# Gated attention: scores as one fp32 matmul per block on a quarter of TensorE's rows, in place of two bf16 matmuls on split operands

**Profiler page.** One profiled execution on the slowest core, in us unless ns is written; L12 is line 12 of the kernel. 1 busy time (PEld: TensorE's weight loads), 2 busy tenths in 40 slices (PEclk: granted clock), 3 DMA queues, 4 the chain that ended last, 5 costly groups with the idle time before them and its releaser, 6 DMA issues. The chain is left out here.

```text
span 2773.8 us, 25677 instructions; the slowest of 8 cores (2751.7 to 2773.8 us)
## 1 busy us (share of the span) xinstructions
PE 1975.3 (71%) x8934; PEld 760.2 (27%) x8934; DVE 2013.9 (73%) x1658; ACT 1071.9 (39%) x1403; POOL 1508.9 (54%) x722
## 2 busy tenths in 40 slices
PE   7864326666666666666666657583999999999998
PEld 3321101111111111111111112341443333357776
DVE  2897979999999999999999955794356665214443
ACT  3755644443444443444443411001114445324443
POOL 0388549999999999999999940042220000000000
PEclk9987655666565666565666669796679999869999
DMA  2234495633526171716344046964000000000000
GB/s 68 96 129 146 148 261 143 157 103 111 141 70 167 54 206 35 205 50 158 102 115 136 16 136 190 177 78 39 0 1 1 1 1 1 0 0 1 7 7 12
DMA packets 118093, 240.65 MB, mean 87 GB/s; under 512 B 44128, under 2 KB 49296, under 8 KB 117584
## 3 DMA queue, kind: packets, MB, share of 16 engines
q1 hardware_dynamic: 117968, 239.03, 33.1%
HBM read 167.98 MB, written 71.01 MB: 86 GB/s over the span
## 5 line engine op out<-in xcount | busy, mean ns | idle before, releaser
L721 POOL TENSOR_TENSOR b_inp<-ahead_room,b_b_row 128x1024 f32<-128x1024 f32 x384 | 895.8, 2371 | 13.2 <-DMA b_b_row<-row_scratch 13.2
L845 PE MATMUL b_p_y<-b_hc,kept_ident 64*64 64x512 f32 x3072 | 664.2, 952 | 255.3 <-POOL b_hc L733 255.3
L756 ACT ACTIVATE b_p_decay<-ahead_room,ahead_a_neg 128x1024 f32<-128x1024 f32 x384 | 429.3, 1118 | 691.9 <-DVE b_hid L797 691.9
L797 DVE TENSOR_TENSOR_SCAN b_hid<-b_p_decay,b_carry,b_inp 128x1024 f32<-128x1024 f32 x288 | 667.9, 2340 | 35.5 <-ACT b_p_decay L756 26.0
L733 POOL TENSOR_TENSOR b_hc<-b_hid,b_c_row 128x1024 f32<-128x1024 f32 x144 | 340.8, 2367 | 0.0
L807 DVE TENSOR_TENSOR b_hc<-b_hid,b_p_c 128x1024 f32<-128x1024 f32 x240 | 287.3, 1197 | 28.0 <-issue 24.2
L828 PE MATMUL b_p_c<-ahead_c_split,b_sel 48*64 48x512 bf16 x960 | 139.6, 566 | 224.9 <-DVE b_hc L807 194.6
L845 PEld LDWEIGHTS b_p_y<-b_hc,kept_ident 64*64 64x64 f32 x3072 | 143.3, 192 | 552.4 <-POOL b_hc L733 455.0
L797 DVE TENSOR_TENSOR_SCAN b_hid<-b_p_decay,b_inp 128x1024 f32<-128x1024 f32 x96 | 217.1, 2280 | 29.2 <-ACT b_p_decay L756 14.3
L1556 DVE TENSOR_REDUCE g_part_max<-g_p_s 128x1 f32<-128x1024 f32 x128 | 155.3, 1221 | 97.8 <-PE g_p_s L1663 96.8
L1912 DVE TENSOR_REDUCE h_part_max<-h_p_s 128x1 f32<-128x1024 f32 x64 | 78.4, 1224 | 179.2 <-PE h_p_s L2018 179.2
(11 more groups left out here) (210 smaller groups left out, 2748.8 us busy)
## 6 DMA issues: line engine op xcount, KB each, us to landing
b_b_row<-row_scratch SPq DMA_DIRECT2D x128, 512.0 KB, 8.5
b_c_row<-row_scratch SPq DMA_DIRECT2D x48, 512.0 KB, 6.6
xs_scratch<-a_xs SPq DMA_DIRECT2D x16, 768.0 KB, 5.9
dt_scratch<-a_dt SPq DMA_DIRECT2D x16, 768.0 KB, 6.2
dtx_scratch<-a_dtx SPq DMA_DIRECT2D x16, 768.0 KB, 6.9
ahead_room<-dt_scratch SPq DMA_DIRECT2D x24, 512.0 KB, 4.3
ahead_room<-dtx_scratch SPq DMA_DIRECT2D x24, 512.0 KB, 6.2
ahead_room<-xs_scratch SPq DMA_DIRECT2D x24, 512.0 KB, 7.0
```

The costliest lines, as they stand in the source:

```text
L721: pool.tensor_tensor(inp[:, u % NU, :], dtx[:, g % 2, :], b_row[:, n, :], ALU.mult).then_inc(s["input"], 1)
L756: act.activation(p_decay[:, u % ND, :], dt[:, g % 2, :], ACT.Exp, scale=a_neg[:, g % EB, n:n + 1]).then_inc(s["decay"], 1)
L797: dve.tensor_tensor_scan(hid[:, u % NH, :], p_decay[:, u % ND, :], inp[:, u % NU, :], start, ALU.mult, ALU.add).then_inc(s["scan"], 1)
L845: mm = pe.matmul(p_y[half(j), i, :], ident[half(i), half(i)], hc[half(i), u % NY, m * TT:(m + 1) * TT], start=False, stop=last)
```

**Timings so far.**

| | value |
|---|---|
| median time (3 runs) | 2770.17 us (2764.72 to 2785.61) |
| profiled execution, its own time | 2775.69 us |
| its span, slowest core | 2773.8 us (cores 2751.7 to 2773.8) |
| gated attention (scores and what surrounds them) | about 1960 to 2400 us of the span |
| TensorE busy over the span | 1975.3 us (71%) |
| VectorE busy | 2013.9 us (73%) |
| ScalarE busy | 1071.9 us (39%) |
| GpSimd busy | 1508.9 us (54%) |

**Computes.**

```python
def _L2_conv_ref(x, Wq, Wk, Wv, Wout):
    q = jnp.einsum('oc,bchw->bohw', Wq, x)
    k = jnp.einsum('oc,bchw->bohw', Wk, x)
    v = jnp.einsum('oc,bchw->bohw', Wv, x)
    B, Ci, H, W = k.shape
    kf = k.reshape(B, Ci, H * W)
    vf = v.reshape(B, Ci, H * W)
    beta = jnp.einsum('bchw,bcL->bLhw', q, kf)
    beta = jax.nn.softmax(beta, axis=1)
    out = jnp.einsum('bLhw,bcL->bchw', beta, vf)
    att = jax.nn.sigmoid(jnp.einsum('oc,bchw->bohw', Wout, out))
    return att * x + x
```

**Patch.** q and k are no longer split. The projection weights are repeated in four groups of 32 columns (before: three), so q and k come out in fp32, repeated in the four quarters of the 128 partitions, and ScalarE copies each once to SBUF (q_rows, k_rows). A block of scores is one fp32 matmul over the 24 rows (25 with the row of negative maxima) of one quarter; the two blocks of a slot use two quarters, and successive slots alternate between quarters 0, 1 and quarters 2, 3. The row of ones that goes with the maxima comes into k_rows through the bias of ScalarE's copy. The maxima stay in fp32: one copy on VectorE instead of four operations, one store, and four loads, one for each quarter. The split on VectorE and GpSimd (eight tiles) goes.

```diff
-            for t in range(NT):
-
-
-                pool.wait_ge(s["rest"], t + 1)
-                freed(pool, s["split"], t, 2)
-                pool.tensor_tensor(rest[:, t % 2, 1, :], raw[:, t % 2, 1, :], k_hhh[0:R3, t * TT:(t + 1) * TT],
-                                   ALU.subtract).then_inc(s["rest_k"], 1)
...
+        def quarter(key, j, rows):
+            first = DP * (at[key] % 2 * 2 + j)
+            return slice(first, first + rows)
+
...
                 hold(sp, s["sp_go"], s["max_st"], (t + 1) * 16)
-                sp.dma_start(second[R3:R3 + 3, 0, t * TT:(t + 1) * TT], rowmax_d[:, t * TT:(t + 1) * TT]
-                             ).then_inc(s["max_row"], 16)
+                for r in range(G):
+                    sp.dma_start(q_rows[DP * r + D:DP * r + D + 1, t * TT:(t + 1) * TT], rowmax_d[:, t * TT:(t + 1) * TT]
+                                 ).then_inc(s["max_row"], 16)
...
-                both = slot(("qk", t))[0:R3, :]
-                freed(act, s["rest"], t, 2)
-                act.activation(q_high[:, t % 2, :], both[:, 0:TT], ACT.Copy)
-                act.activation(k_hhh[0:R3, cols], both[:, TT:], ACT.Copy).then_inc(s["high"], 1)
-                freed(act, s["split"], t, 2)
-                act.activation(raw[:, t % 2, :, :], both.rearrange("p (i t) -> p i t", i=2), ACT.Copy
+                if t == 0:
+                    act.wait_ge(s["den_sel"], 1 + G)
+                act.activation(q_rows[:, cols], slot(("qk", t))[:, 0:TT], ACT.Copy)
+                act.activation(k_rows[:, cols], slot(("qk", t))[:, TT:], ACT.Identity, bias=den_sel[:, 0:1]
                                ).then_inc(s["emptied_by_act"], 1)
...
-            def split(t):
-                if t < NT:
-                    cols = slice(t * TT, (t + 1) * TT)
-                    dve.wait_ge(s["emptied_by_act"], count(("qk", t)))
...
-                high, middle, low = (max_t[:, t % 2, i, :] for i in range(3))
-                dve.tensor_copy(high, p_m[0:QB, 0:128]).then_inc(s["max_step"], 1)
...
+                dve.tensor_copy(max_t[:, t % 2, :], p_m[0:QB, 0:128]).then_inc(s["max_t"], 1)
...
                 if k < MAX_T and i == 0:
 
-                    pe.wait_ge(s["ones"], 1)
-                    pe.wait_ge(s["split"], 2 * h + 2)
+                    pe.wait_ge(s["emptied_by_act"], count(("qk", 2 * h + 1)))
                     pe.sem_inc(s["pe_go"], 1)
-                rows = slice(i * 128, (i + 1) * 128)
                 for j in range(2):
-                    c = slice(h * PAIR + j * TT, h * PAIR + (j + 1) * TT)
-                    to = slot(key)[:, j * TT:(j + 1) * TT]
-                    pe.matmul(to, second[0:R3, 0, rows], k_hhh[0:R3, c], start=True, stop=False)
-                    mm = pe.matmul(to, q_hmh[:, rows], second[0:R3, 1, c], start=False, stop=True)
+                    r = quarter(key, j, D)
+                    mm = pe.matmul(slot(key)[:, j * TT:(j + 1) * TT], q_rows[r, i * 128:(i + 1) * 128],
+                                   k_rows[r, h * PAIR + j * TT:h * PAIR + (j + 1) * TT], start=True, stop=True)
                 mm.then_inc(s["filled"], 1)
...
                 for j in range(2):
-                    k = slice((2 * u + j) * 128, (2 * u + j + 1) * 128)
-                    to = slot(key)[:, j * TT:(j + 1) * TT]
-                    pe.matmul(to, k_hhh[0:R3 + 3, k], second[0:R3 + 3, 0, c], start=True, stop=False)
-                    mm = pe.matmul(to, second[0:R3, 1, k], q_hmh[:, c], start=False, stop=True)
+                    r = quarter(key, j, D + 1)
+                    mm = pe.matmul(slot(key)[:, j * TT:(j + 1) * TT], k_rows[r, (2 * u + j) * 128:(2 * u + j + 1) * 128],
+                                   q_rows[r, c], start=True, stop=True)
                 mm.then_inc(s["filled"], 1)
...
-        self.g_wq, self.g_wk = sb("g_wq", [128, 2, 96]), sb("g_wk", [128, 2, 96])
+        self.g_wq, self.g_wk = sb("g_wq", [128, 2, 128]), sb("g_wk", [128, 2, 128])
...
-        for g in range(3):
+        for g in range(4):
             by_channel(self.g_wq, v["wqt"], slice(32 * g, 32 * g + n))
             by_channel(self.g_wk, v["wkt"], slice(32 * g, 32 * g + n))
```

More of the change, by code:

```diff
@@ L1331, in gated_attention @@
     DP = 32
-    R3 = 3 * DP
     VC = DP
@@ L1356, in gated_attention @@
     for t in range(NT + 1):
-        plan += [("qk", t), ("v", t)] * (t < NT) + [("split", t)]
+        plan += [("qk", t), ("v", t)] * (t < NT)
         while early < min(MAX_T, (t - EARLY_LAG) * QB // 2):
@@ L1409, in gated_attention @@
         den_sel = sb("den_sel", [128, 128])
[L1410 to L1418, removed]
+        q_rows = sb("q_rows", [128, L])
+        k_rows = sb("k_rows", [128, L])
         va = sb("va", [128, KB, DP])
@@ L1421, in gated_attention @@
         neg_max = sb("neg_max", [128, KB])
-        max_t = sb("max_t", [QB, 2, 3, 128], BF16)
-        max_rest = sb("max_rest", [QB, 128])
+        max_t = sb("max_t", [QB, 2, 128])
         prob = sb("prob", [128, NP, PAIR])
@@ L1431, in gated_attention @@
         s = {k: sem("g_" + k) for k in (
-            "made", "less", "den_sel", "ones", "va_ones", "filled", "emptied_by_act", "emptied_by_dve", "high", "rest", "rest_k", "mid", "split", "max",
-            "max_mm", "max_step", "max_t", "max_st", "max_row", "weighed", "o_sb", "den", "recip", "normed", "gate",
-            "out", "sp_go", "pe_go", "pool_go")}
+            "made", "den_sel", "va_ones", "filled", "emptied_by_act", "emptied_by_dve", "max",
+            "max_mm", "max_t", "max_st", "max_row", "weighed", "o_sb", "den", "recip", "normed", "gate",
+            "out", "sp_go", "pe_go")}
         block = ctx.enter_context(nc.Block())
@@ L1446, in maxima @@
                 hold(sp, s["sp_go"], s["max_t"], t + 1)
-                sp.dma_start(rowmax_d[:, t * TT:(t + 1) * TT].rearrange("r (k p) -> k r p", p=128),
-                             max_t[:, t % 2, :, :]).then_inc(s["max_st"], 16)
+                sp.dma_start(rowmax_d[:, t * TT:(t + 1) * TT].rearrange("r (k p) -> (r k) p", p=128),
+                             max_t[:, t % 2, :]).then_inc(s["max_st"], 16)
                 hold(sp, s["sp_go"], s["max_st"], (t + 1) * 16)
-                sp.dma_start(second[R3:R3 + 3, 0, t * TT:(t + 1) * TT], rowmax_d[:, t * TT:(t + 1) * TT]
-                             ).then_inc(s["max_row"], 16)
+                for r in range(G):
+                    sp.dma_start(q_rows[DP * r + D:DP * r + D + 1, t * TT:(t + 1) * TT], rowmax_d[:, t * TT:(t + 1) * TT]
+                                 ).then_inc(s["max_row"], 16)
             maxima(0)
@@ L1459, in _ @@
         def _(pool):
[L1460 to L1470, removed]
             pool.memset(den_sel[:, :], 0.0).then_inc(s["den_sel"], 1)
@@ L1475, in _ @@
                                    base=-(DP * r + D), pattern=[[0, 128]], channel_multiplier=1).then_inc(s["den_sel"], 1)
-            for t in range(NT):
-                pool.wait_ge(s["rest"], t + 1)
-                freed(pool, s["split"], t, 2)
-                pool.tensor_tensor(rest[:, t % 2, 1, :], raw[:, t % 2, 1, :], k_hhh[0:R3, t * TT:(t + 1) * TT],
-                                   ALU.subtract).then_inc(s["rest_k"], 1)
[L1483 to L1486, removed]
+            pool.memset(va[:, :, D:DP], 0.0).then_inc(s["made"], 1)
+            pool.wait_ge(s["made"], 1)
+            pool.memset(va[:, :, D:D + 1], 1.0).then_inc(s["va_ones"], 1)
         @block.scalar
@@ L1534, in _ @@
         def _(dve):
-            dve.wait_ge(s["less"], 5)
-            def split(t):
-                if t < NT:
-                    cols = slice(t * TT, (t + 1) * TT)
-                    dve.wait_ge(s["emptied_by_act"], count(("qk", t)))
[L1541 to L1551, removed]
             def maximum(k):
@@ L1604, in _ @@
             for what, n in plan:
-                if what == "split":
-                    split(n)
-                elif what == "max":
+                if what == "max":
                     maximum(n)
@@ L1634, in project @@
                     for h in range(2):
-                        mm = pe.matmul(slot(key)[0:R3, i * TT:(i + 1) * TT], w[channels(h), h, :],
+                        mm = pe.matmul(slot(key)[:, i * TT:(i + 1) * TT], w[channels(h), h, :],
                                        x[channels(h), h, t * TT:(t + 1) * TT], start=(h == 0), stop=(h == 1))
@@ L1682, in scores @@
                 if u == 0:
-                    pe.wait_ge(s["max_row"], (t + 1) * 16)
+                    pe.wait_ge(s["max_row"], (t + 1) * 16 * G)
                     pe.sem_inc(s["pe_go"], 1)
@@ L2235, in four_layers @@
     att_d = [scratch(f"attended{j}_scratch", (CB * FLAT[j],)) for j in range(3)]
-    max2_d = scratch("max2_scratch", (3, L), BF16)
+    max2_d = scratch("max2_scratch", (1, L))
     with ExitStack() as ctx:
```

**After the run.** Run time went up by 1.4%.

With the change the kernel takes 2809.92 us (median of 4 runs, 2794.46 to 2814.28), before 2767.76 us on the same chip. The ratio is 1.0135, 95% interval 1.0082 to 1.0187: slower by 1.35%, about 37 us (the two medians differ by 42 us). Part of an execution can run at a lower clock on one die, whatever the kernel, and all ratios in this text leave such executions out: none of the kernel before or the changed one, but one of four with two quarters, two of five with the 128-row filler and six of ten with two halves.

The account below looks back on a forecast made before the run. The prediction took TensorE to bound the gated attention, with the three slots as the new limit. About 21 us there plus some 6 us from removed splits and early maxima gave 2770 - 27 = 2743 us, 8 in 10 between 2675 and 2810.

Parts of the forecast that it names:

- TensorE bounds the stage; a pair of overlapping fp32 blocks costs as much as four bf16 matmuls.: Gated attention: TensorE busy 37.15 of 39 us; an overlapping fp32 pair takes about 0.87 us, like four bf16 matmuls.
- Quarters of the rows overlap.: Score blocks: maxima and softmax pairs overlap, about 1.2 us for four blocks against 1.74; without overlap, kernel above 2950 us.
- A step (one slot for the softmax, one for the maxima, half a weighing) takes 2.0 us, a tile 36 us.: Gated attention: sixteen steps of about 2.0 us make 32 us, plus 4; an eighth takes 36 us instead of 39.
- the weighing: Gated attention: matmuls of 1.07 us on all rows every second step raise a step from 1.65 to about 2.0 us.
- the passage through the three slots: New limit in gated attention: fills, ScalarE and VectorE reads and hand-overs take 4.95 us for three steps, 1.65 each.
- The rest of a tile: Each eighth of gated attention: output projection and normalisation, which stalls the slots, add 4 us.
- seven such gains: Gated attention: an eighth takes 36 us instead of 39, about 21 us over seven.
- TensorE stays at full clock.: Gated attention: the summed step uses matmul times at full clock; a falling clock is named only as a risk.
- the strongest way to a slower kernel: Gated attention: TensorE waits more, its clock falls for about half the stage, fills double; kernel about 2815 us.
- The scan: Another stage, cited for the clock risk: there 63% busy went with a granted clock of 0.62.
- The projections give 6 us more.: Ahead of the tiles: removed splits and early blocks of maxima, partly overlapped, give some 6 us more.

Follow-up runs that it names:

- 128-row filler: Changed kernel plus two unread bf16 matmuls over 128 rows in six of eight double steps per tile, at the 0.36 us wait; 1.0205 of the time before.

**Why the prediction was wrong.**

The prediction was 2743 us, a gain of 1%; the kernel became slower by 1.35% (interval 0.82 to 1.87%), 2809.92 against 2767.76 us.

**The main cause.** TensorE's granted clock falls to its lower level, 1.2 in place of 2.4 GHz, for long stretches of the gated attention, because the fp32 matmuls use only 24 or 25 of the 128 rows each. A tile of 512 queries took 41.33 us before, at a granted clock of 1.00. With the change it takes 40.7 us where the clock stays up for nearly all of it, 54.2 us where it is at 0.62 on the mean, and 45.9 us on the mean of the full tiles. That the rows do it is shown by two pairs of kernels in which nothing else differs in TensorE's stream. With the fp32 matmuls one after the other on all 128 rows a tile took 67.2 us at a clock of 1.00; with the same number and order of matmuls on one quarter of the rows it took 123.0 to 129.6 us at 0.51 to 0.54, with TensorE busy for 100% of the time in both. With two overlapping matmuls on two halves of 64 rows the kernel took 1.0033 of the time before (0.9997 to 1.0069), each tile at a clock of 1.00; with the same two on two quarters 1.0702 (1.0656 to 1.0748), the tiles at 0.55 to 0.98.

In the changed kernel waits time the falls: 39 of 46 came right behind one of the two waits of 1.15 and 1.17 us that each tile has, the others behind a wait of 0.57 to 0.90 us. The kernel before, with its matmuls on 96 rows, passed a wait of 1.23 us in each tile at 1.00.

Point by point:

- *TensorE bounds the stage; a pair of overlapping fp32 blocks costs as much as four bf16 matmuls.* Right. With two halves of the rows a pair takes 0.85 to 0.99 us against 0.87 us, and the kernel takes the time of the kernel before.
- *Quarters of the rows overlap.* Right, and better than the 1.2 us that was expected: the four matmuls of two slots issue in 0.97 us at full clock. In the kernel with one matmul over all 128 rows after the other, two took 1.81 us, 0.91 each. The Trainium skill, "TensorE: Matmul & The Clock Gate", in Part 3 on packing small matmuls, gives 3.07 times for four row tiles of 32 rows and 512 columns. By this case's traces four go in 0.97 us that would take 3.62 us in a row, 3.7 times.
- *A step (one slot for the softmax, one for the maxima, half a weighing) takes 2.0 us, a tile 36 us.* This term was mis-sized. At full clock a double step takes 4.40 us, 2.20 a step, where the kernel before took 4.57 us, 2.29 a step. Without the weighing a step takes 1.70 us, near the 1.65 us that were summed from the passage through the three slots; the weighing, which uses all rows and overlaps with nothing, was priced at 0.35 us a step and takes half of 1.00. In each double step one pair for the softmax and one for the maxima overlap; the other two don't, as the last waits 0.36 us for ScalarE to empty a slot. The rest of a tile takes about 5 us instead of 4. At full clock a whole tile takes 39.8 us (four tiles of the kernel with the 128-row filler stayed at 1.00), 1.5 us less than before. The prediction had 36 against 39, and 39 us was the length of a stretch in the trace, not of a tile, which took 41.33. It also counted seven such gains, where only five of the seven stretches between the first and the last reciprocal are full tiles.
- *TensorE stays at full clock.* This is the step that turned the sign: the sum has no term for the clock. A fall was named as the strongest way to a slower kernel, at 2815 us, with slower by over 1% given 0.23. That 2815 lies so near the measured 2809.92 is luck in part, as its mechanism was only half right. It had the clock fall because TensorE waits more. TensorE does wait more (about 3.0 us of a tile of 40.7 against 1.9 of 41.33), and the falls come right behind waits. But what lets the clock fall, and keeps it down, is the few rows: it stayed at 0.50 for 28 and 39 us with TensorE busy for all of them, and on one quarter without any wait it was at 0.51 to 0.54. Filling the 0.36 us waits with two matmuls over 128 rows gave 1.0205 of the time before (1.0165 to 1.0245), with 32 rows 1.0145 (1.0091 to 1.0199); the two longer waits stayed, and the clock fell behind them as before. The scan, where 63% busy went with a clock of 0.62, was a poor row to argue from, as it says nothing of rows.
- *The projections give 6 us more.* The other way: from the first projection to the first reciprocal the time grew by 13.0 us on the mean of the cores. In the kernel before, with bf16 blocks of maxima on 96 rows between the projections, the clock rose from 0.50 to 0.76 and 0.81; with 24 rows it stayed at 0.50. With two halves of 64 rows that stretch was back at its former length (152.0 us on the mean of the cores, before 153.4). That kernel has no splits either, so removing them gave at most the 1.4 us between the two.

The sum by the traces, mean of eight cores: 13.0 us in the projections and 23.1 us from the first to the last reciprocal, 36 us, against 37 us measured by the ratio. The small gain of a tile at full clock is contained in it.

The Trainium skill, "TensorE: Matmul & The Clock Gate", in Part 1, says that the gate sets the clock "based on how busy the PE has been recently". Busy in the sense of the profile's column, this case's runs don't bear it out: in the tiles 100% busy went with 1.00 on all rows and with 0.51 on one quarter.

What stays open: whether it is the rows addressed or the rows with data other than zero that count. A half of 64 rows holds two repeats of 24 channels and zeros between them, so the runs don't separate the two. How much of the loss would go if only the two longer waits were shortened was not tried. How much work over all rows would hold the clock beside the quarters was not found either; two short matmuls in most double steps were too little. And rows are not the only thing: in the kernel before, while q, k and the values are projected over 128 rows, TensorE was busy for 100% of 12 us at a clock of 0.50, and what holds it down there was not looked into.

**What to carry to other kernels.**

Before packing small contractions into quarters of the rows, ask what keeps the clock up: where TensorE is the bound and the packing leaves rows idle at any moment, read the granted clock of the stretch and price it at both levels. Look for the waits in it as well: behind waits of about 1.2 us that did no harm on 96 rows the clock fell here on quarters. If the tiles' overlap is not full, repeating the operands over more rows costs little or no time on TensorE and can keep the clock (here 1.0033 against 1.0702 of the time before for the same stream; the one kind of tile took 41.9 us at 1.00, the other 42.4 us at 0.98). And an overlap between two users of a ring of slots must be drawn step by step with the other work in the queue, as a slot that comes free late takes it away for every second step.

**What was not expected of the hardware.**

- At the same 100% busy share, fp32 matmuls of 512 columns ran at a granted clock of 1.00 over 128 rows and at 0.51 to 0.54 over 24; tiles with two halves of 64 rows in parallel at 1.00, with two quarters at 0.55 to 0.98.
- With the quarters the clock could fall behind a wait of 1.15 or 1.17 us and then stay at 0.50 for up to 39 us in which TensorE never waited. It did not fall behind each of them: on one core it held through a wait of 1.15 us (2120 to 2124 us, 2.76 us busy of 4 us) and fell 16 us later, behind one of 1.17 us. On 96 rows it held through 1.23 us in every tile.
- The same tile on the same core took between 40.7 and 54.2 us in one execution of the changed kernel, where the kernel before repeated its full tile, 41.33 us, to within 0.02 us on all cores.
